# Cross attention: the row add and six routing logits on GpSimd, squares summed a turn ahead

## The edit

The row add moves to GpSimd, with a semaphore to it (`A_div`) and one back (`A_x_bias`, which has counted to B in the first stage). GpSimd takes the logits of blocks 0 to 5, as a product and eight halving adds. VectorE keeps those of blocks 6 and 7. The sum of squares and its epsilon are taken for the `coming` block, between the division and the copy of the keys, and the statistics come after the copy. In the last turn the ranks of blocks 0 to 3 come ahead of the diagonals. The doubling of X goes to ScalarE, in two parts.

```diff
+        def crossed(p):
+            return WK[3][:, p, H2 * PAD:H2 * PAD + C]
...
+            def logit(b):
+                if b == 0:
+                    pool.wait_ge(w5_in, 96)
+                pool.drain()
+                pool.tensor_tensor(F["junk"], X[:, b, :], wr, ALU.mult)
+                pool.drain()
+                n = C // 2
+                while n:
+                    pool.tensor_tensor(F["junk"][:, 0:n], F["junk"][:, 0:n], F["junk"][:, n:2 * n], ALU.add)
+                    pool.drain()
+                    n //= 2
+                pool.tensor_scalar(F["logit"][:, b:b + 1], F["junk"][:, 0:1], br, None, ALU.add).then_inc(S["F_logit"], 1)
+
             def turn(new, old):
                 if old:
-                    norm_tail(*old, 4)
+                    j, p = old
+                    b = 2 * j + p
+                    pool.wait_ge(S["A_div"], nth(j, p, before=B))
+                    pool.tensor_tensor(R[:, p, :], X[:, b, :], crossed(p), ALU.add).then_inc(S["A_x_bias"], 1)
+                    norm_tail(j, p, 4)
+                    if b < B - 2:
+                        logit(b)
...
-            def normalise_qk(j, p):
+            def mean_squares(j, p):
                 dve.wait_ge(S["E_sq"], nth(j, p))
                 dve.tensor_reduce(msq[:, p, :], WK[2][:, p, 0:512].rearrange("p (h d) -> p h d", d=D2), AX.X, ALU.add)
                 dve.drain()
                 dve.tensor_scalar(msq[:, p, :], msq[:, p, :], RMS_EPS, None, ALU.add)
+
+            def normalise_qk(j, p):
                 dve.drain()
...
                 if b == B - 1:
+                    mean_squares(0, 0)
                     normalise_qk(0, 0)
...
-            def residual(j, p):
+            def heads_divided(j, p):
                 dve.wait_ge(S["E_o"], nth(j, p))
...
                 dve.drain()
-                att = WK[3][:, p, H2 * PAD:H2 * PAD + C]
-                dve.tensor_tensor(att.rearrange("p (h d) -> p h d", d=D2), o[:, :, 0:D2],
-                                  rec[:, p, 0:H2].unsqueeze(2).broadcast_to([P, H2, D2]), ALU.mult)
-                dve.drain()
-                r_free(j, p, 4)
-                dve.tensor_tensor(R[:, p, :], X[:, j * 2 + p, :], att, ALU.add)
+                dve.tensor_tensor(crossed(p).rearrange("p (h d) -> p h d", d=D2), o[:, :, 0:D2],
+                                  rec[:, p, 0:H2].unsqueeze(2).broadcast_to([P, H2, D2]), ALU.mult).then_inc(S["A_div"], 1)
+
+            def row_stats(j, p):
+                dve.wait_ge(S["A_x_bias"], nth(j, p, before=B))
                 ln_stats(j, p, 4)
...
-            def turn(new, old):
+            def turn(new, old, coming):
                 if new and new != (0, 0):
                     normalise_qk(*new)
                 if new is None:
-                    for b in range(EARLY, B - 1):
-                        logit(b)
-                    diagonals(range(EARLY, B - 1))
                     dve.wait_ge(S["F_got"], 16)
                     ranks(0, EARLY, F["row"])
                     picks(0, EARLY)
+                    logit(B - 2)
+                    dve.wait_ge(S["F_logit"], B - 1)
+                    diagonals(range(EARLY, B - 1))
                 if old:
-                    residual(*old)
+                    heads_divided(*old)
+                if coming:
+                    mean_squares(*coming)
                 if new:
                     copy_kT(*new)
-                    b = 2 * new[0] + new[1] - 2
-                    if b == 0:
-                        dve.wait_ge(w5_in, 96)
-                    if 0 <= b < EARLY:
-                        logit(b)
-
-            staggered(dve, turn)
+                if old:
+                    row_stats(*old)
+
+            staggered_ahead(turn)
...
-            dve.tensor_scalar(F["R"], X[:, :, :], 2.0, None, ALU.mult)
...
+            act.wait_ge(normed, 1 + 5 * B)
+            act.activation(F["R"][:, 0:B - 1, :], X[:, 0:B - 1, :], ACT.Copy, scale=2.0)
+            act.wait_ge(normed, 2 + 5 * B)
+            act.activation(F["R"][:, B - 1, :], X[:, B - 1, :], ACT.Copy, scale=2.0)
             act.wait_ge(S["F_rank"], 3)
```

## The computation

```python
def xattn(x, context, Wq, Wk, Wv):               # 32 heads of 8
    q = heads(x @ Wq.T)
    k, v = heads_interleaved(context @ Wk.T, context @ Wv.T)
    q, k = rmsnorm(q), rmsnorm(k)                # mean of squares over the 8 of a head
    return softmax(q @ k.T * 8 ** -0.5) @ v

def ffn(x, Wr, br, W1, b1, W2, b2):
    logits = (x @ Wr + br)[..., 0]
    weights, idx = top_k(logits, 16)             # the kernel: 16 of each of 8 row blocks' 128
    out = gelu(x[idx] @ W1 + b1) @ W2 + b2
    return x.at[idx].add(softmax(weights) * out)

x = layernorm(x + xattn(x, ctx, ...))
x = layernorm(x + ffn(x, ...))
```

## Where the time went without the edit

| what | before |
|---|---|
| median of 3 runs | 652.02 us |
| the profiled execution, its own time | 651.26 us |
| its span | 649.5 us |
| PE busy | 565.1 us (87%) |
| DVE busy | 455.4 us (70%) |
| ACT busy | 251.2 us (39%) |
| POOL busy | 313.6 us (48%) |
| from 560 to 580 us of the span: PE, DVE, ACT, POOL busy | 17.83, 17.03, 13.72, 2.25 us |
| from 580 to 600 us of the span: PE, DVE, ACT, POOL busy | 17.09, 17.46, 14.85, 4.17 us |
| granted TensorE clock, 580 to 600, 610 to 620, 620 to 630 us | 1.00, 0.67, 0.57 |

### Its profile

The page is one execution under the profiler, slowest core; times in us unless marked ns, Lnnn a source line. Parts: engine busy times, 40 slices in busy tenths (PEclk is TensorE's granted clock), DMA queues, the critical chain, the costliest instruction groups (busy, mean ns, idle before and its releaser), DMA issues.

```text
span 649.5 us, 11405 instructions
## 1 busy us (share of the span) xinstructions
PE 565.1 (87%) x4043; PEld 456.5 (70%) x4043; DVE 455.4 (70%) x982; ACT 251.2 (39%) x736; POOL 313.6 (48%) x387
## 2 busy tenths in 40 slices
PE   1799979885889899998789999999999889988782
PEld 0687758774788566665778898898898577766672
DVE  4999999999874732221777777776754468888846
ACT  3323323323323333332042532542443468676420
POOL 0135566676633077765376767767755122121201
PEclk9999989996879999999799999999999999999867
DMA  7200000253002233502100001400000000000001
GB/s 269 62 20 18 17 17 17 45 219 130 9 26 82 111 105 118 200 26 89 33 18 16 2 17 50 179 1 2 0 2 1 9 10 19 10 10 18 2 1 66
DMA packets 15177, 33.19 MB, mean 51 GB/s; under 512 B 2609, under 2 KB 11601, under 8 KB 14225
## 3 DMA queue, kind: packets, MB, share of 16 engines
q1 hardware_dynamic: 12768, 25.91, 11.9%
q0 software_dynamic: 2208, 6.03, 3.0%
q10 hardware_dynamic: 144, 0.52, 0.3%
HBM read 27.32 MB, written 5.14 MB: 50 GB/s over the span
## 4 chain that ended last, share of the span: by engine, by line
PE 37%; issue 26%; POOL 11%; DVE 11%; POOLq 8%; ACT 3%; DMA 2%; DVEq 2%; SPq 0%; ACTq 0%
PE PS L2044 7%; PE PS L2002 6%; PE PS L1912 4%; PE PS L2018 3%; POOL WK L306 3%; PE PS L1763 2%; POOLq L584 2%; POOL shift L571 2%; POOLq L589 2%; PE PS L1933 2%; POOL X L548 2%; PE PS L2028 1%; ACT WK L1575 1%; PE PS L1931 1%; PE PS L2037 1%
## 5 line engine op out<-in xcount | busy, mean ns | idle before, releaser
L1382 ACT ACTIVATE WK<-PS 128x256 f32<-128x256 f32 (+4 forms) x158 | 65.0, 450 | 75.2 <-PE PS L2028 14.3
L2002 PEld LDWEIGHTS PS<-XT,big 128*128 128x128 f32 x512 | 61.3, 197 | 9.6 <-DVE WK L1210 6.2
L2002 PE MATMUL PS<-XT,big 128*128 128x128 f32 x512 | 65.5, 283 | 2.6 <-DVE WK L1183 2.1
L1575 ACT ACTIVATE WK<-PS,nmx 128x64 f32<-128x64 f32 (+1 forms) x128 | 41.5, 353 | 64.3 <-DVE nmx L1218 64.3
L2044 PE MATMUL PS<-big,WK 128*128 128x256 f32 x256 | 56.7, 380 | 0.7 <-ACT WK L1382 0.7
L2044 PEld LDWEIGHTS PS<-big,WK 128*128 128x128 f32 x256 | 48.1, 190 | 7.7 <-ACT WK L1382 1.5
L544 POOL TENSOR_TENSOR ve<-mv,const 128x1 f32<-128x1 f32 x16 | 3.0, 190 | 102.8 <-DVE mv L743 102.8
L306 POOL TENSOR_TENSOR WK<-down 128x320 f32<-128x320 f32 x32 | 22.0, 720 | 61.8 <-DVE WK L812 61.8
L689 POOL TENSOR_TENSOR WK<-WK 128x512 f32<-128x512 f32 x32 | 41.2, 1287 | 19.0 <-DVE WK L1210 19.0
L1210 DVE TENSOR_TENSOR WK<-PS,const 64x512 f32<-64x512 f32 x64 | 44.1, 688 | 0.9
L1720 PE MATMUL PS<-WK,const 128*128 128x256 f32 x192 | 42.6, 380 | 0.3 <-DVE WK L857 0.2
(11 more groups left out here) (316 smaller groups left out, 1393.3 us busy)
## 6 DMA issues: line engine op xcount, KB each, us to landing
gu_w<-in_gu_w SPq DMA_DIRECT2D x1, 3528.0 KB, 11.3
WK<-taps_dram SPq DMA_DIRECT2D x16, 128.0 KB, 2.9
WK<-in_expert_down_w SPq DMA_DIRECT2D x1, 2048.0 KB, 7.7
big<-in_wq SPq DMA_DIRECT2D x1, 2048.0 KB, 7.7
big<-in_wo SPq DMA_DIRECT2D x1, 2048.0 KB, 7.8
signs<-back_dram SPq DMA_DIRECT2D x8, 256.0 KB, 2.8
down<-in_ctxE SPq DMA_DIRECT2D x1, 1536.0 KB, 12.0
x_dram<-X SPq DMA_DIRECT2D x8, 128.0 KB, 1.7
```

The source lines that it names most:

```text
L1382: return act.activation(dst, src, ACT.Copy)
L1575: last = act.activation(weights(i)[:, n * w:(n + 1) * w], PS[:, k, n * w:(n + 1) * w], ACT.Exp, bias=nmx[:, b % 2, h:h + 1], scale=D1 ** - ...
L2002: last = pe.matmul(item_ps(2 + i)[:, n * T:(n + 1) * T], wq[:, k, c:c + D1], XT[:, b % 2, k, :], start=(k == 0), stop=(k == KC - 1))
```

## A guess before measuring

It took TensorE and ScalarE's loop to bound cross attention once VectorE fell to about 10.4 us a turn. Seven turns' 1.5 us plus the tail's 1.3 us made 2.8 us; with some issue gaps, 649.0 us, range 646.0 to 651.4 us.

## Measured

The kernel needs nearly the same time, 0.32% less.

With the change the kernel took 650.21 us (median of 10 runs, 648.37 to 651.31) against 652.03 us (median of 10 runs, 651.00 to 652.93). The ratio is 0.9968, 95% interval [0.9957, 0.9978]: 1.8 us less, where 3.0 us less had been forecast (649.0 us).

What follows compares the result with a forecast made beforehand.

Steps and rivals of the forecast that it cites:

- issue gaps: Gaps of 0.4 us in instruction issue; some may go too, with 0.2 us allowed beyond the 2.8 us sum.
- Two loops meet in a turn, and VectorE gets out of the way: Cross attention: VectorE falls from about 11.4 to 10.4 us a turn; TensorE and ScalarE's loop keeps all but 0.2 us.
- Seven turns at 0.2 us give 1.5 us: Cross attention: key copy about 0.2 us earlier relative to the transposes each turn, 1.5 us over seven turns.
- The squares may stand ahead of the copy: Cross-attention turn: squares, about 0.93 us with epsilon add, precede the key copy, which still starts about 0.2 us earlier.
- VectorE is relieved by the row add and by the logit: Cross-attention turn: VectorE loses the row add (0.43 us) and a 0.6 us logit, and no longer binds.
- The last turn gives 1.2 us, less 0.4 for the hop, plus 0.5 for the doubling, 1.3 in all: Last turn and tail: earlier ranks and heads give 1.2 us, the hop takes 0.4, the doubling wins 0.5; 1.3 us.
- the hop: Last turn: sending the row add through GpSimd takes 0.4 us back from the gain.
- the doubling: Tail: doubling the residual (1.22 us) leaves VectorE; overlap with TensorE's row of the last logit leaves 0.5 us won.
- TensorE's heads as the limit: Last turn: division could start near 611.5, but TensorE delivers the heads only at 611.91, against 613.19 before.
- The way to a slower kernel, GpSimd's sums stretching VectorE: Cross attention: GpSimd's sums stretch VectorE's turn by a tenth, to 11.4 us; about 654 us. Slower by over 0.2%: 0.08.

## Review

### Why the prediction was right in direction and too large

The change took 1.8 us off (652.03 to 650.21 us), where 3.0 us had been forecast. The main cause is a pair of gains on VectorE, of which the first is lost again without the second. In cross attention the seven turns, from one block's key transposes to the next, lost 0.99 us in sum, since VectorE lost the row add and stopped being the slower loop. The last turn lost 1.16 us, since two routing logits and the row add left VectorE there and the ranks of blocks 0 to 3 came ahead of the wait for block 6. Put in alone, the turn's part (row add on GpSimd, squares ahead of the key copy, statistics behind it) made the kernel slower, 653.94 us. With the last turn's order alone undone it took 653.47 us, and with only the logits moved 655.21 us. No run put in the last turn's part alone.

**A part of both gains is luck, by the traces.** The forecast allowed 0.2 us for "issue gaps", pauses of 0.43 us on VectorE where 0.07 us is usual and the profile shows no wait. Before, one lengthened the fifth turn (11.72 us against 11.37 in the sixth) and one stood in the last turn; after, neither shows. That is about 0.35 us of the 0.99 and 0.35 us of the 1.16. The gaps come at the same places in the count of VectorE's instructions (see the last section), so taking instructions out of VectorE's program put other instructions there. That these hide the gaps is read from the traces; no run shifts the count alone. The forecast had not said which of them would go, or why.

**Two loops meet in a turn, and VectorE gets out of the way: right, with two sizes off.** After the change VectorE waits 0.28 us a turn for ScalarE, and the turn is 11.05 us. Against the turns with a logit and without a gap (11.38 and 11.37 us) that is 0.33 us, where 0.2 had been forecast from an earlier key copy. The copy came only 0.09 us earlier; most of the gain is that TensorE's transposes no longer wait for VectorE's casts. They started 1.13 us after the start of the projection ahead of them, and now start 0.87 us after it. VectorE needs 11.05 - 0.28 = 10.77 us a turn and not the forecast 10.4, since GpSimd's sum stretches its casts by 0.26 us.

**Seven turns at 0.2 us give 1.5 us: this step failed.** (Seven times 0.2 is 1.4.) It took all seven turns as alike, and they gave 0.99 us. Only the four in which VectorE took a logit were at 11.24 to 11.72 us; together they lost 1.73 us. The first two and the last, without a logit, had stood at 10.86 and 10.87 us, and grew by 0.74 us together. In the first two the loop of TensorE and ScalarE was the slower one, and the key copy had come early enough for the scores to start 1.93 and 2.09 us after the transposes. With the squares ahead of it they start at 2.53 us, and the turn is 0.19 us longer. With the squares behind the copy the first turn took 10.87 us again. The second turn has another 0.23 us from an issue gap, which the third gives back. The seventh is set by VectorE, before and after: TensorE waited 1.31 and then 1.50 us for its casts, and there GpSimd's sum costs. With the logits back on VectorE that turn took 10.49 us and not 10.98.

**The squares may stand ahead of the copy: right.** With the squares moved behind the copy the kernel took 654.14 us and the turns 11.52 us. VectorE cannot copy the keys until about 1.1 us after TensorE starts on them. The squares use a part of that time and put the copy off to 1.7 us; behind the copy they lie whole on VectorE's own loop, with the statistics, the normalisation and the next transposes.

**VectorE is relieved by the row add and by the logit: the first was enough.** With the logits back on VectorE the turns took 77.43 us, against 77.31 with the change. Its worth lay elsewhere: in the last turn two logits on VectorE cost 1.24 us.

**The last turn gives 1.2 us, less 0.4 for the hop, plus 0.5 for the doubling, 1.3 in all: near, with two terms off.** The "hop" is the row add's way through GpSimd, the "doubling" that of X, which left VectorE. Taken from the last transposes, the last division came 1.49 us earlier (12.29 to 10.80 us), with the 0.35 us of the gap in it. The forecast had TensorE's heads as the limit, but they were ready at 608.99 + 1.45 = 610.44 us, and VectorE began at 611.37. In the last turn no block is coming, so no squares stand ahead of the key copy, and ScalarE began its exponentials 2.47 us after the transposes, not 3.37 (the gap stood ahead of that copy too). The hop cost 0.33 us. The doubling gave 0.04 us and not 0.5: from the last statistics to the last gather it took 8.33 us before and 8.29 after. VectorE used to double X while TensorE formed the row of the last logit; now it waits 1.01 us for that row.

**The way to a slower kernel, GpSimd's sums stretching VectorE: real, and escaped by timing.** With the logits alone moved, GpSimd's sum began 0.45 us after the first of VectorE's eight short steps of the inverse root, stretched them from 2.37 to 3.45 us, and the turn to 11.8 us. Leaving out GpSimd's halving adds took 4.0 us off that kernel. In the change the statistics come right ahead of those steps, 0.28 us and not 2.30 us, and GpSimd's layer norm waits for them. So the sum starts 2.6 us after the first step (573.91 against 571.34), beside the casts. It lengthens the pair of 128x768 casts from 1.03 to 1.29 us, and that falls within VectorE's slack in all turns but the seventh. The Trainium skill, GPSIMD Engine Reference, section Specifications, has GpSimd's SBUF interfaces as shared with VectorE, with contention from VectorE instructions in a 2-port performance mode or with two SBUF inputs. By that the traces agree for these steps: 128x64 products of two SBUF operands went from 0.23 to 0.50 us, while the product with a PSUM operand beside the adds stayed at 0.69 us. It runs both ways: GpSimd's 128x128 add took 0.46 us beside the short steps and 0.76 us beside the casts.

What is left open is the 0.16 us after the last statistics; the granted clock of TensorE there differs (0.57 before and 0.66 after, in the stretch from 620 to 630 us), and no run separates the two. Open too is the 0.65 us by which the unchanged part ahead of cross attention was longer in the trace after; over the traces of all eight kernels its end lay anywhere from 520.33 to 521.48 us, so it need not be the change's.

### What to carry to other kernels

Look at the turns one by one before multiplying a gain by their number: a mean turn hid two kinds, and the change helped one and hurt the other. Work put ahead of a copy costs only what it runs on after the copy's input has come, and in a loop that VectorE limits the same work behind the copy is paid in full. Work moved from VectorE to GpSimd slows what VectorE does beside it, so it has to fall beside slack. A gap that comes with the count of instructions can move onto or off the path by any change of code, so look for such gaps in both traces before giving their worth to the change. And an order that hides a wait has to be looked at again whenever the thing it waits for comes later.

### What the runs showed of the hardware

- GpSimd and VectorE slowed each other on fp32 operands in SBUF: VectorE's 128x64 steps beside its widest adds took 0.39 to 0.52 us and not 0.23, the second cast of the 128x768 pair took 0.81 us and not 0.55, GpSimd's 128x128 add 0.76 us and not 0.46, its 128x32 add 0.56 us and not 0.25.
- A routing logit of 256 products and a sum took VectorE about 0.63 us and GpSimd about 5.3 us (573.91 to 579.19), with eight short adds in the latter.
- VectorE showed single gaps of mostly 0.43 us with no wait in the profile ("issue"), where 0.07 us is usual. They make a turn 11.37 us that is otherwise 11.03 us (both with the logits back on VectorE). In the traces of all eight kernels one stands at VectorE's 1088th instruction, drains counted; in the kernel before the next two stand 128 and 256 instructions on (571.65 and 602.95 us). In the kernel after nothing shows at those two, where VectorE's instructions stand queued with no pause between them.
